# Vision tower on one core: the last normalization by tokens, routing in single instructions, the residual by transfers

## What was changed

- `norm(3)` is gone. The router's products and the transposes to `x_tok` read `h`. The mean of each expert's weights over the features is subtracted from the weights during the second block (two small products into the tile `fro` and a VectorE subtraction), and a column of 1/256 beside them gives each token's mean. Squares of `h` are multiplied by `mean_set` for the mean square. The variance, its root and the offset are then made with tokens on partitions (`mean3`, `var3`, `rstd3`, `offset3`), and applied to the scores and, in ScalarE's copies, to `x_tok`.
- Softmax, spread and search: one instruction for all six groups in place of two; the search reads the bank of the turned scores, and the ninth value comes from a reduction in place of a second search of eight and a copy.
- The residual's matmuls are gone: ScalarE copies the raw rows to `h_rows`, 16 transfers put them into `res` in the middle of the experts, and the last step adds `four` to `res`.
- In the first block the cumulative sums stand ahead of the queries of the first head pair on TensorE, ScalarE and VectorE; the gate's weights are padded from 16 to 80 columns.

The diff, cut to its core (tile lists, declarations and the moved blocks' second halves are left out):

```diff
                 sp.dma_start(w_mlp[m % 6], io["mlp"][:, m * PIECE:(m + 1) * PIECE]).then_inc(mlp_loaded[m % 6], 16)
+                if m == 10:
+                    sp.wait_ge(rows_copied, 6)
+                    for g, (t0, r) in enumerate(GRP):
+                        for i in range(r // S):
+                            b = t0 // S + i
+                            k, p, t = b // 4, b // 2 % 2, b % 2
+                            sp.dma_start(res[64 * t:64 * t + S, k, D * p:D * p + D],
+                                         h_rows[S * i:S * i + S, g, :]).then_inc(rows_moved, 16)
...
+                    if c == 0:
+                        pe.wait_ge(la_done, 1)
...
+                        last.then_inc(tiles_filled, 1)
                     w = piece("qkgo", c)
                     for hf in range(2):
                         project2(("q0", c, hf), w, 0)
...
-                if c == 0:
-                    pe.wait_ge(la_done, 1)
...
                     if c == 1 and e == 5:
                         pe.wait_ge(dora_sq, 4)
                         p = open_tile("fro")
+                        pe.wait_ge(loaded["choice"], 16)
+                        for kc in range(KC):
+                            mm(p[:, 16:16 + E3], mean_set[:, :], choice3[:, kc, 0:E3], start=(kc == 0), stop=(kc == KC - 1))
                         mm(p[:, 0:4], const("ones"), fro[:, 0:4], start=True, stop=True).then_inc(tiles_filled, 1)
...
+            route, meansq = open_tile("route"), open_tile("meansq3")
+            for p in (route, meansq):
+                mm(p[:, 4 * RC:6 * RC], constb("ident"), constb("select")[:, 0:2 * RC], start=True, stop=True)
+            pe.wait_ge(dve_evac, evacuated("fro"))
+            for hf in range(2):
+                pe.wait_ge(out2_added, 2 * hf + 2)
+                for gi in BY_HALF[3 * hf:3 * hf + 3]:
+                    t0, n = GRP[gi]
                     for kc in range(KC):
-                        for t in range(2):
-                            b = 4 * k + 2 * p + t
-                            at = kc * T + b * S
-                            mm(four[k][64 * t:64 * t + 64, D * p + 128 * kc:D * p + 128 * kc + 128],
-                               h_all[:, at:at + 64], ident, start=(p == 0 and kc == 0), stop=True, skip_group_check=True)
-
-            residual(0)
-            residual(1)
-
-
-            pe.wait_ge(loaded["choice"], 16)
-            p = open_tile("route")
-            for gi in BY_HALF:
-                t0, n = GRP[gi]
-                pe.wait_ge(normed, 6 + t0 // HT + 1)
-                for kc in range(KC):
-                    last = mm(p[0:n, gi * RC:(gi + 1) * RC], hn[:, kc, t0:t0 + n], choice3[:, kc, :],
-                              start=(kc == 0), stop=(kc == KC - 1))
+                        last = mm(route[0:n, gi * RC:(gi + 1) * RC], h[:, kc, t0:t0 + n], choice3[:, kc, :],
+                                  start=(kc == 0), stop=(kc == KC - 1))
             last.then_inc(tiles_filled, 1)
+            for hf in range(2):
+                pe.wait_ge(squared, 6 + hf + 1)
+                for gi in BY_HALF[3 * hf:3 * hf + 3]:
+                    t0, n = GRP[gi]
+                    for kc in range(KC):
+                        last = mm(meansq[0:n, gi * RC:(gi + 1) * RC], sq[:, hf, kc, t0 - hf * HT:t0 - hf * HT + n],
+                                  mean_set[:, 0:RC], start=(kc == 0), stop=(kc == KC - 1))
+            last.then_inc(tiles_filled, 1)
+
             def tokens_of(g2):
                 p = open_tile("x_tok", g2)
                 for i in range(2):
                     t0, r = GRP[2 * g2 + i]
                     for kc in range(KC):
                         last = nc.tensor.transpose(p[0:r, i * D + kc * 128:i * D + (kc + 1) * 128],
-                                                   hn[:, kc, t0:t0 + r], ident)
+                                                   h[:, kc, t0:t0 + r], ident)
                 last.then_inc(tiles_filled, 1)
 
-            tokens_of(0)
-            tokens_of(1)
+            for g2 in range(3):
+                tokens_of(g2)
+            keep_busy(4, four[3])
             p = open_tile("probs_t")
             pe.wait_ge(spread_done, 1)
             for gi, (_, r) in enumerate(GRP):
...
-            tokens_of(2)
+            keep_busy(FILL3, four[3])
             p = open_tile("rank_t")
-            residual(2)
-            pe.wait_ge(dve_evac, evacuated("probs_t"))
-            mm(p[0:GMAX, 0:128], pt[:, 0:GMAX], ident, start=True, stop=True)
             mm(p[0:GMAX, 128:256], constb("ident")[0:GMAX, 0:GMAX], constb("other_image")[0:GMAX, :],
-               start=False, stop=True, skip_group_check=True)
-            residual(3)
+               start=True, stop=True, skip_group_check=True)
             pe.wait_ge(rank_done, 1)
             mm(p[0:GMAX, 128:256], pt[:, GMAX:2 * GMAX], ident, start=False, stop=True,
                skip_group_check=True).then_inc(tiles_filled, 1)
+            p = open_tile("value_t")
+            pe.wait_ge(dve_evac, evacuated("probs_t"))
+            mm(p[0:GMAX, 0:128], pt[:, 0:GMAX], ident, start=True, stop=True).then_inc(tiles_filled, 1)
             first = open_tile("gather", 0)
-            keep_busy(3, first)
             pe.wait_ge(act_evac, evacuated("x_tok", 2))
             for g in BY_HALF:
                 t0, r = GRP[g]
-                pe.wait_ge(pick_done, t0 // HT + 1)
+                if t0 < HT:
+                    pe.wait_ge(pick_done, 1)
+                else:
+                    pe.wait_ge(dve_evac, evacuated("rank_t"))
...
-                              y_tok[0:72, b, :], start=False, stop=True, skip_group_check=True)
+                              y_tok[0:72, b, :], start=True, stop=True)
...
-            norm(3)
+            nc.scalar.preload_act_table_set("natural_log_exp_and_others")
+            for hf in range(2):
+                act.wait_ge(out2_added, 2 * hf + 2)
+                act.wait_ge(tiles_filled, filled("meansq", 2, hf))
+                A(sq[:, hf], h[:, :, hf * HT:(hf + 1) * HT], ACT.Square).then_inc(squared, 1)
+            act.wait_ge(var_done, 7)
+            A(rstd3[0:GMAX], var3[0:GMAX], ACT.Ln).then_inc(act_step, 1)
+            stepped[0] += 1
+            act.wait_ge(act_step, stepped[0])
+            A(rstd3[0:GMAX], rstd3[0:GMAX], ACT.Exp, scale=-0.5).then_inc(rstd_done, 1)
             act.wait_ge(shifted3, 1)
-            for r, a, b in ((GMAX, 0, 4), (76, 4, 6)):
-                last = A(pwork[0:r, a:b, :], pwork[0:r, a:b, :], ACT.Exp)
-            last.then_inc(exp3_done, 1)
-            for g2 in range(3):
-                r = GRP[2 * g2][1]
-                act.wait_ge(tiles_filled, filled("x_tok", g2))
-                A(x_tok[0:r, 2 * g2:2 * g2 + 2, :], bank("x_tok", g2)[0:r, :].rearrange("p (g n) -> p g n", g=2),
-                  ACT.Copy).then_inc(act_evac, 1)
+            A(pwork[0:GMAX], pwork[0:GMAX], ACT.Exp).then_inc(exp3_done, 1)
+            act.wait_ge(offset3_done, 1)
+            for g in range(6):
+                r = GRP[g][1]
+                act.wait_ge(tiles_filled, filled("x_tok", g // 2))
+                last = A(x_tok[0:r, g, :], bank("x_tok", g // 2)[0:r, D * (g % 2):D * (g % 2) + D], ACT.Identity,
+                         bias=offset3[0:r, g:g + 1], scale=rstd3[0:r, g:g + 1])
+                if g % 2:
+                    last.then_inc(act_evac, 1)
+            for g in range(6):
+                r = GRP[g][1]
+                A(h_rows[0:r, g, :], bank("x_tok", g // 2)[0:r, D * (g % 2):D * (g % 2) + D],
+                  ACT.Copy).then_inc(rows_copied, 1)
...
+            by_group = lambda p: p[0:GMAX, 0:6 * RC].rearrange("p (g n) -> p g n", n=RC)
             p = bank("route")
-            for r, a, b in both:
-                last = V.tensor_reduce(psum3[0:r, a:b, 0], p[0:r, a * RC:b * RC].rearrange("p (g n) -> p g n", n=RC)[:, :, 0:E3],
-                                       AXX, ALU.max)
+            last = V.tensor_reduce(psum3[0:GMAX, :, 0], by_group(p)[:, :, 0:E3], AXX, ALU.max)
             settle(last)
-            for r, a, b in both:
-                last = V.tensor_tensor(pwork[0:r, a:b, :], p[0:r, a * RC:b * RC].rearrange("p (g n) -> p g n", n=RC)[:, :, 0:E3],
-                                       psum3[0:r, a:b, :].to_broadcast([r, b - a, E3]), ALU.subtract)
-                last.then_inc(*((dve_evac, 1) if a == 0 else (shifted3, 1)))
+            V.tensor_tensor(pwork[0:GMAX, :, :], by_group(p)[:, :, 0:E3],
+                            psum3[0:GMAX, :, :].to_broadcast([GMAX, 6, E3]), ALU.subtract)
+            last = V.tensor_copy(mean3[0:GMAX], by_group(p)[:, :, E3])
+            last.then_inc(dve_evac, 1)
+            dve.wait_ge(dve_evac, evacuated("route"))
+            dve.wait_ge(ninth_set, 1)
+            last = V.tensor_tensor(offset3[0:GMAX], mean3[0:GMAX], mean3[0:GMAX], ALU.mult)
+            settle(last)
+            dve.wait_ge(tiles_filled, filled("meansq3"))
```

(179 more changed lines are left out.)

11 lines of the change are left out of this document (removed).

## The program it belongs to

```python
h = tokens(x)                                    # 16 x 38 x 256
h = h + L0_attn(layernorm(h))                    # cum = cumsum(-softplus(x @ Wa + ba)); decay = exp(cum_i - cum_j)
h = h + L0_ffn(layernorm(h))
h = h + L1_attn(layernorm(h))                    # ends in out @ out_w.T + out_b
# last block, on x = layernorm(h)
probs = softmax(einsum('bsd,ed->bse', x, choice_w))
G, I = top_k(swapaxes(probs, -1, -2), 9)         # per image and expert
x_in = take_along_axis(x[:, None], I[..., None], axis=2)
x_mlp = einsum('bekf,efd->bekd', silu(einsum('bekd,edf->bekf', x_in, w1)), w2)
out = h + zeros_like(x).at[b_idx, I].add(G[..., None] * x_mlp)
```

## Where the time went without the edit

| what | value |
|---|---|
| runs | 417.63, 419.09, 420.25 us |
| profiled execution, its own time | 416.32 us |
| its span | 414.5 us |
| TensorE matmul (PE) busy | 387.0 us (93%) |
| VectorE (DVE) busy | 284.7 us (69%) |
| ScalarE (ACT) busy | 194.5 us (47%) |
| GpSimd (POOL) busy | 83.7 us (20%) |
| mean granted TensorE clock | 0.995 |
| share of PE in the chain that ended last | 73% |

### Profiler output for the unedited kernel

The page is one execution under the profiler, slowest core; times in us unless marked ns, Lnnn a source line. Parts: engine busy times, 40 slices in busy tenths (PEclk is TensorE's granted clock), DMA queues, the critical chain, the costliest instruction groups (busy, mean ns, idle before and its releaser), DMA issues.

```text
span 414.5 us, 8834 instructions
## 1 busy us (share of the span) xinstructions
PE 387.0 (93%) x3511; PEld 336.2 (81%) x3511; DVE 284.7 (69%) x567; ACT 194.5 (47%) x450; POOL 83.7 (20%) x58
## 2 busy tenths in 40 slices
PE   8899998999999789999999999999799979899996
PEld 5677887888888458898998999999795866799983
DVE  0586367947877987778994998799798688640112
ACT  1587576537677437761344254225405545322123
POOL 0344054516564422320000002000000050020000
PEclk9999899999999999999999999999999999999999
DMA  8726110100101010694441365266100000007812
GB/s 294 304 94 203 69 52 0 52 2 26 53 17 62 1 51 2 181 258 146 134 132 58 111 195 140 83 150 247 51 2 0 3 5 2 2 2 206 261 43 101
DMA packets 15400, 39.30 MB, mean 95 GB/s; under 512 B 2744, under 2 KB 3768, under 8 KB 15232
## 3 DMA queue, kind: packets, MB, share of 16 engines
q1 hardware_dynamic: 13776, 37.51, 28.9%
q10 hardware_dynamic: 1584, 1.23, 0.9%
HBM read 37.53 MB, written 1.20 MB: 93 GB/s over the span
## 4 chain that ended last, share of the span: by engine, by line
PE 73%; DVE 11%; ACT 5%; issue 3%; DMA 3%; POOL 2%; SPq 2%; DVEq 0%; ACTq 0%
PE ring L741 10%; PE ring L742 8%; PE ring L743 8%; PE acc L741 5%; PE acc L742 5%; PE acc L743 5%; PE ring L1247 4%; PE ring L1258 4%; PE ring L731 3%; SPq L607 2%; PE ring L870 2%; PE acc L676 2%; PE ring L799 2%; DMA raw<-in_pieces 2%; ACT region_x L1430 2%
## 5 line engine op out<-in xcount | busy, mean ns | idle before, releaser
L741 PE MATMUL ring<-hn_hi,w_hi 128*128 128x304 f32 x256 | 82.4, 322 | 2.5 <-POOL w_lo L2207 1.5
L742 PE MATMUL ring<-hn_lo,w_hi 128*128 128x304 f32 x256 | 77.6, 303 | 0.0
L743 PE MATMUL ring<-hn_hi,w_lo 128*128 128x304 f32 x256 | 77.2, 302 | 0.0
L741 PEld LDWEIGHTS ring<-hn_hi,w_hi 128*128 128x128 f32 x256 | 48.4, 189 | 7.5 <-POOL w_lo L2207 1.9
L741 PE MATMUL acc<-act_hl,w_hi 128*128 128x304 f32 x160 | 49.4, 309 | 4.2 <-POOL act_hl L2240 2.4
L742 PEld LDWEIGHTS ring<-hn_lo,w_hi 128*128 128x128 f32 x256 | 48.4, 189 | 0.1
L743 PEld LDWEIGHTS ring<-hn_hi,w_lo 128*128 128x128 f32 x256 | 48.5, 189 | 0.0
L742 PE MATMUL acc<-act_hl,w_hi 128*128 128x304 f32 x160 | 48.3, 302 | 0.0
L743 PE MATMUL acc<-act_hl,w_lo 128*128 128x304 f32 x160 | 48.1, 301 | 0.0
L2207 POOL TENSOR_TENSOR w_lo<-raw,w_hi 128x1024 fp32r<-128x1024 f32 (+1 forms) x16 | 36.9, 2317 | 45.2 <-ACT w_hi L1357 45.1
L1973 DVE TENSOR_TENSOR act_hl<-region_x 128x1216 fp32r<-128x1216 f32 x32 | 44.8, 1420 | 0.3
(11 more groups left out here) (292 smaller groups left out, 774.2 us busy)
## 6 DMA issues: line engine op xcount, KB each, us to landing
raw<-in_pieces SPq DMA_DIRECT2D x26, 512.0 KB, 4.1
region_x<-onehot_rows SPq DMA_DIRECT2D x56, 152.0 KB, 3.9
region_x<-in_mlp SPq DMA_DIRECT2D x9, 512.0 KB, 4.8
raw<-in_mlp SPq DMA_DIRECT2D x7, 512.0 KB, 4.1
region_x<-in_patches SPq DMA_DIRECT2D x6, 288.0 KB, 5.4
csb<-in_csb SPq DMA_DIRECT2D x1, 1514.0 KB, 13.5
raw<-in_pieces SPq DMA_DIRECT2D x4, 256.0 KB, 3.1
out<-region_x SPq DMA_DIRECT2D x4, 256.0 KB, 2.0
```

The costliest lines, as they stand in the source:

```text
L741: mm(out, w[0][cols_w], x[0][cols_x], start=start, stop=False)
L742: mm(out, w[0][cols_w], x[1][cols_x], start=False, stop=False)
L743: return mm(out, w[1][cols_w], x[0][cols_x], start=False, stop=stop)
```

## On the chip

Slower: a run takes 1.6% more time than it did.

The changed kernel takes 425.37 us (median of 5 runs, 424.81 to 425.90), the kernel before 419.09 us beside it (416.36 to 421.13). The ratio is 1.0155, with a 95% interval of 1.0105 to 1.0204: slower by about 6 us. The profiled execution has a span of 423.6 us instead of 414.5, and TensorE's mean granted clock is 0.984 instead of 0.995.

A forecast was written before the change was run, and what follows sets the result against it. Between last attention projection and experts no engine is full; a chain of small steps sets when the TensorE-bound experts begin. Picking 4.1 us earlier, nothing counted at the start, gate weights and small products costing tenths: 415.0 us, range 412.8 to 418.0.

The forecast's parts named there:

- The router reads h itself, its second half ends near 350.85 and the mean squares at 353.2: Routing after the last attention projection: second half starts at 349.65, takes half of 2.36 us; mean-square products take another 2.36 us.
- Variance to spread is a chain of 2.7 to 3.3 us: Routing, variance through softmax to spread: mostly single instructions of 0.15 to 0.25 us plus hand-overs, 2.7 to 3.3 us.
- Picking starts near 358.9 to 359.2, 4.1 us earlier: End of routing, before the experts: picking moves from 363.16; about 1 us from residual products no longer ahead of the rank product.
- The prediction's own terms (355.9 to 356.5, then 0.37, 1.9 and 0.3): Routing's end: scores' transposition starts near 356.2 and takes 0.37, search about 1.9, one product about 0.3 us, then picking.
- At the start I count nothing: First block: the sums merely trade places with the queries on TensorE, so no gain or loss was counted.
- The row transfers are issued while TensorE has work and should land long before the final addition: Middle of the experts: sixteen transfers land well before the final addition, which replaces a copy of the same size.
- The row transfers hold back the loads of expert weights in SyncE's queue and the additions wait; with two stalls of 4 us it ends near 423: Experts, strongest way to the other side: two stalls of 4 us, ending near 423; no chance of its own.

## Afterwards

### Why the prediction was wrong: routing as forecast, the transfers put at nothing

**The main cause.** The sixteen transfers that put the residual's rows into place were issued in the middle of the experts, ahead of the last five weight loads in the same queue. TensorE then waited 11.3 us for the seventh expert's weights and ran its next two products in 6.6 instead of 3.9 us, at a granted clock of 0.5 (1.2 GHz): 14.0 us lost, against 4.6 us gained by the start of the experts. With the transfers left out and all else changed the kernel took 411.92 us instead of 425.37; with them alone added, the kernel before went from 417.21 to 430.15 us.

**How they delay the weights, in two parts.** First, each transfer occupied SyncE for about 0.6 us (up to 1.1), so the loads behind them were issued late: the last of the sixteen ended at 388.42, one microsecond after TensorE had run dry. Second, the loads then also landed slowly: the decisive one took 8.99 us. With 32 rows in each transfer instead of 38, number and place unchanged, the load took 4.79 us and the wait fell to 5.8 us. With two transfers behind each of eight loads, 38 rows cost 418.94 us and 32 rows 411.69. So the shape with 38 rows has a price of its own, 7.2 us there, that bytes (84%) and number (the same) don't explain.

The second part is a queue on two of the 16 DMA engines. In the changed kernel's trace two row packets were in flight for 12.6 of the 15.0 us in which any were, and the last ended only at 395.48. Each load in the traces ends with sixteen completion signals: fourteen of the decisive load's were in by 394.80, the last two came at 398.51 and 398.60. By these times the two late shares cost 3.8 of the 11.3 us of waiting, and the late issue the rest. With 32 rows up to fifteen row packets were in flight, they were through at 388.67, and the load's sixteen signals came within 0.6 us of each other. The Trainium skill, in "DMA: Bandwidth & Descriptors", section "Why a DMA increments its semaphore by 16 and not by 1", says that a transfer issued from SyncE runs on the largest number of engines up to 16 that divides its outermost dimension: 2 for 38 rows, 16 for 32. The traces agree with it, in the packets in flight and in the two late signals. The mean DMA share during the rows doesn't tell the two apart: it was 0.13 to 0.17 with 38 rows and 0.16 to 0.17 with 32.

**The steps of the prediction, one by one, in short.** Each stands ahead of the colon, what was measured behind it.

- The router reads h itself, its second half ends near 350.85 and the mean squares at 353.2: they ended at 350.67 and 352.83. Right.
- Variance to spread is a chain of 2.7 to 3.3 us: from 352.93 to 355.61, 2.7 us. Right, at the lower end.
- Picking starts near 358.9 to 359.2, 4.1 us earlier: it started at 358.57, 4.6 us earlier. Right in mechanism, half a microsecond short; 0.28 us of it came from ahead of the last projection. The prediction's own terms (355.9 to 356.5, then 0.37, 1.9 and 0.3) add up to 358.5 to 359.1, a little earlier than the figure it used.
- At the start I count nothing: the net was those 0.28 us. The first value product began at 27.09 instead of 25.60, and this was regained behind it. Which part of the change did either wasn't tried alone.
- The row transfers are issued while TensorE has work and should land long before the final addition: this is the step that failed. What it says of the rows was true: the last landed at 396.18, and the final addition began at 415.06. But it asked only who waits for the rows, and not what stands behind them in the queue, and so put the transfers at nothing in the sum. Five weight loads stood behind them, and the transfers cost 13.5 us.
- The row transfers hold back the loads of expert weights in SyncE's queue and the additions wait; with two stalls of 4 us it ends near 423: this was named as the strongest way to the other side, without a chance of its own; all times slower by over 1% were given 0.06. That the loads are held back was right. The additions did not wait for the rows, and the size was short: one wait of 11.3 us and 2.7 us at half clock, 14.0 us instead of 8.
- Without the transfers the gain was as forecast or somewhat larger: 4.1 us forecast; measured 411.92 us beside 417.21 for the kernel before, 5.3 us, and 4.7 us between the spans of the two traces (409.8 instead of 414.5).

### What to carry to other kernels

Work moved from an engine to transfers isn't free because its own result is needed late: count the issues (here 0.6 us and more each, 12 us in all) and set them against the slack of what stands behind them in the queue. Without the transfers the decisive load was issued at 380.16 and landed at 384.91, for a product that began at 387.44, which leaves 2.5 us. Where small transfers must share a queue with such a stream, put them between its loads and give them a number of rows that spreads over many DMA engines (here 32 instead of 38): only both together brought the loss to nothing. The runs with 32 rows leave six rows of each image unmoved, so a complete kernel with the residual at 411.7 us isn't shown, and no run sent the rows from another queue.

### What the runs showed that was not expected

- An issue of a 38-row, 38 KB transfer within the core's memory took SyncE 0.57 to 1.12 us, longer than that of a 512 KB weight load (mostly 0.33 to 0.58 us). With 32 rows it still took 0.51 us and more: the time of an issue goes hardly with its bytes.
- Spreading small transfers between large ones is not enough by itself: with 38 rows the second issue of a pair took 1.4 to 1.7 us in the last three pairs, where the first took 0.58, and a load took 9.55 us to land.
- A gap of 5.8 us in TensorE's work was as dear per product behind it as one of 11.3 us: in both runs the next product ran at the half clock, 4.21 us, and the one behind it in 2.4 us.
